# A two-layer feature-interaction tower: layer 0 in three fp32r products a tile, far pairs two strips at a time

**Trace summary.** The page is one execution under the profiler, slowest core; times in us unless marked ns, Lnnn a source line. Parts: engine busy times, 40 slices in busy tenths (PEclk is TensorE's granted clock), DMA queues, the critical chain, the costliest instruction groups (busy, mean ns, idle before and its releaser), DMA issues.

```text
span 901.0 us, 13302 instructions
## 1 busy us (share of the span) xinstructions
PE 861.1 (96%) x3462; PEld 648.7 (72%) x3462; DVE 752.1 (83%) x2296; ACT 658.2 (73%) x2199; POOL 723.0 (80%) x452
## 2 busy tenths in 40 slices
PE   0589999999999999999999999999999999999998
PEld 0247777777777777777777777777777777777863
DVE  0328899888999999888998989888988989889882
ACT  2167788777877788777877777777887778777832
POOL 6749998888888888888888888888877777777750
PEclk9899999999999999999999999999999999999999
DMA  7850432206320342306230243306320152200000
GB/s 186 189 112 4 112 81 46 59 4 155 71 70 4 78 92 58 71 3 156 69 71 3 51 107 71 71 4 146 79 57 13 23 129 68 68 1 1 1 1 0
DMA packets 41329, 58.32 MB, mean 65 GB/s; under 512 B 22052, under 2 KB 29572, under 8 KB 37157
## 3 DMA queue, kind: packets, MB, share of 16 engines
q1 hardware_dynamic: 36677, 54.88, 26.3%
q0 software_dynamic: 4096, 2.11, 1.8%
q10 hardware_dynamic: 480, 0.49, 0.2%
HBM read 54.29 MB, written 3.15 MB: 64 GB/s over the span
## 4 chain that ended last, share of the span: by engine, by line
PE 94%; POOL 2%; DMA 1%; DVE 1%; issue 1%; ACT 1%; ACTq 0%; SPq 0%
PE vec_sums L648 13%; PE vec_sums L649 13%; PE act_sums L648 13%; PE vec_sums L650 13%; PE act_sums L650 13%; PE act_sums L649 13%; PE ps L638 13%; POOL emb L241 2%; DMA x_shift<-x_rows 1%; PE ps L642 1%; PE vec_sums L737 1%; DVE cur L565 1%; PE act_sums L732 0%; PE ps L631 0%; ACT scaled L405 0%
## 5 line engine op out<-in xcount | busy, mean ns | idle before, releaser
L405 ACT ACTIVATE scaled<-act_sums,xs 128x128 f32<-128x128 f32 x2048 | 585.0, 370 | 172.9 <-PE act_sums L650 172.3
L565 DVE SCALAR_TENSOR_TENSOR cur<-vec_sums,xs,cur 128x128 f32<-128x128 f32 x1920 | 522.5, 340 | 36.4 <-PE vec_sums L650 35.0
L253 POOL TENSOR_TENSOR scaled<-scaled 128x1024 f32<-128x1024 f32 x192 | 461.3, 2403 | 101.5 <-ACT scaled L405 95.3
L648 PE MATMUL vec_sums<-w_lo,cur_hi 128*128 128x512 f32 x512 | 250.9, 490 | 0.4 <-DVE cur L565 0.4
L648 PE MATMUL act_sums<-w_lo,cur_hi 128*128 128x512 f32 x512 | 202.0, 394 | 1.9 <-DVE cur_lo L521 1.5
L649 PE MATMUL vec_sums<-w_hi,cur_hi 128*128 128x512 f32 x512 | 200.2, 391 | 0.0
L650 PE MATMUL vec_sums<-w_hi,cur_lo 128*128 128x512 f32 x512 | 200.1, 391 | 0.0
L650 PE MATMUL act_sums<-w_hi,cur_lo 128*128 128x512 f32 x512 | 200.1, 391 | 0.0
L649 PE MATMUL act_sums<-w_hi,cur_hi 128*128 128x512 f32 x512 | 199.7, 390 | 0.0
L241 POOL DMA_INDIRECT emb<-table,ids_sb x128 | 123.8, 967 | 34.3 <-issue 24.8
L638 PE MATMUL ps<-z,w 128*128 128x512 f32 x256 | 134.6, 610 | 7.3 <-DVE z L508 7.3
(11 more groups left out here) (65 smaller groups left out, 310.4 us busy)
## 6 DMA issues: line engine op xcount, KB each, us to landing
x_shift<-x_rows SPq DMA_DIRECT2D x128, 256.0 KB, 4.8
x_four<-x_rows SPq DMA_DIRECT2D x124, 64.0 KB, 2.9
x_shift<-x_rows SPq DMA_DIRECT2D x93, 64.0 KB, 5.1
x_rows<-xt SPq DMA_DIRECT2D x21, 128.0 KB, 2.2
emb<-table,ids_sb POOLq DMA_INDIRECT x128, 2.4
scaled<-w SPq DMA_DIRECT2D x4, 512.0 KB, 6.4
wt<-W_top SPq DMA_DIRECT2D x2, 512.0 KB
x_rows<-xt SPq DMA_DIRECT2D x3, 96.0 KB, 2.1
```

The source lines that it names most:

```text
L253: nc.gpsimd.tensor_tensor(total, total, halves[:, n], ALU.add).then_inc(part_added, 1)
L405: last = nc.scalar.activation(scaled[:, p % 2, q, e % 2, i * MAPS:(i + 1) * MAPS], act_sums[:, j % ACT_BANKS, i * MAPS:(i + 1) * MAPS], AC ...
L565: nc.vector.scalar_tensor_tensor(out=cur1[:, c % 2, e, :], in0=vec_sums[:, unit % VEC_BANKS, i * MAPS:(i + 1) * MAPS], scalar=factor(c, QU ...
L648: nc.tensor.matmul(bank, hi, w1_lo[:, maps], start=True, stop=False)
```

**Starting point.**

| | before |
|---|---|
| time, median of 3 | 899.31 us |
| the profiled execution: its time / its span | 902.83 / 901.0 us |
| TensorE busy | 861.1 us (96%) |
| VectorE busy | 752.1 us (83%) |
| GpSimd busy | 723.0 us (80%) |
| ScalarE busy | 658.2 us (73%) |
| mean of GpSimd's 128x1024 additions (192 of them) | 2403 ns |
| mean of ScalarE's rounding copy, 128x1024 and 96x512 | 1044 and 622 ns |
| VectorE's group of eight 128x128 chain steps | 2.15 us |
| chain of waits: the first four fp32 tiles of layer 0, from 39.38 us | 6.75 us |
| chain of waits: the DMA of `x_shift` ahead of them, from 30.44 us | 7.64 us |

**Reference program.**

```python
e = stack([tbl_f[ids[:, f]] for f in range(32)], axis=1)      # 512 x 32 fields x 32 dims
x0 = prev = e
for W in (filter_0, filter_1):                                # 32*32 x 128, 32*128 x 128
    z = einsum('bhd,bmd->bhmd', x0, prev).reshape(b, h*m, d)
    prev = relu(einsum('bpd,pn->bnd', z, W[0]));  outs.append(prev)
z = concatenate(outs, axis=1).sum(-1)                         # 512 x 256
h = concatenate([z, dense_ctx], axis=1)
y = relu(relu(h @ W_top1 + b_top1) @ W_top2 + b_top2) @ W_top3
```

**Patch.** Strips 2 to 31 hold each of the four tiles as a rounded part and a remainder: ScalarE makes `z_hi` (two copies of 128x1024 a strip), VectorE `z_lo` (two subtractions of 128x1024), and TensorE takes three fp32r matmuls where one fp32 matmul stood. Strips 0 and 1 stay as they were. The far pairs of two strips share one tile of 96 rows (`x_far`, `z_far`, `far`), whose weights are zero for the other strip's rows, so its loads, product, copy and subtraction come once in two strips; its product reads SBUF alone, where it read `ps_four` before. GpSimd's sums of 128x1024 are made in two pieces of 128x512, each of which waits for its own quad. Step numbers of layer 0's parts move. At the beginning the first two strips are turned and stored together instead of the first alone, the loads of strip 0 end before those of strip 1 are issued, 8 warming matmuls stand where 5 stood, and layer 0 of strip 1 comes later among the first quads.

```diff
@@ constants
-WARMING = 5
+WARMING = 8
+FIRST_TILE_SLOTS = (11, 12, 13, 14)
-POOL_STEPS = 5
+POOL_STEPS = 8
-TILE_SLOTS = (7, 8, 10, 11)
-FAR_SLOT = 13
+TILE_SLOTS = (10, 11, 12, 13)
+FAR_SLOT = 14
+Z_HIGH_SLOTS = (5, 9)
@@ gpsimd, add_pair
                 for n in range(1, QUAD):
-                    pool.wait_ge(act_scaled, HALF * p + 2 * n + 2)
-                    if n > 1:
-                        pool.wait_ge(part_added, POOL_STEPS * p + n - 1)
-                    nc.gpsimd.tensor_tensor(total, total, halves[:, n], ALU.add).then_inc(part_added, 1)
+                    for blk in range(2):
+                        pool.wait_ge(act_scaled, HALF * p + 2 * n + blk + 1)
+                        if n > 1:
+                            pool.wait_ge(part_added, POOL_STEPS * p + 2 * (n - 2) + blk + 1)
+                        nc.gpsimd.tensor_tensor(total[:, blk], total[:, blk], halves[:, n, blk],
+                                                ALU.add).then_inc(part_added, 1)
@@ scalar
+            def z_high(a, piece):
+                act.wait_ge(z_ready, PIECES * a + piece + 1)
+                act.wait_ge(l0_done, a)
+                nc.scalar.copy(z_hi[:, near[piece]], z[:, near[piece]]).then_inc(z_hi_ready, 1)
@@ vector
+            def z_low(a, piece):
+                dve.wait_ge(z_hi_ready, PIECES * (a - PLAIN) + piece + 1)
+                if a > PLAIN:
+                    dve.wait_ge(l0_done, a)
+                nc.vector.tensor_tensor(z_lo[:, near[piece]], z[:, near[piece]], z_hi[:, near[piece]],
+                                        ALU.subtract).then_inc(z_lo_ready, 1)
+            def far_product(g):
...
+                nc.vector.tensor_tensor(z_far[:], x_far[:, g % 2, 0], x_far[:, g % 2, 1],
+                                        ALU.mult).then_inc(z_far_ready, 1)
@@ vector, step
-                        if m < PIECES:
-                            product(a + 2, m)
-                        if m == 4:
-                            far_low(a + 2)
-                        if m == 6:
+                        if m in (0, 2):
+                            product(a + 2, m // 2)
+                        if m == 1 and a % 2 == 0:
+                            far_product((a + 2) // 2)
+                        if m in (3, 4) and a + 2 >= PLAIN:
+                            z_low(a + 2, m - 3)
+                        if m == 5 and a % 2 == 0:
+                            far_low((a + 2) // 2)
+                        if m == 7:
                             take_cur0(a + 2)
                             add(acc0, acc0_done, a + 2, ps0[:])
@@ tensor, layer1
-                nc.tensor.matmul(ps0[:], w0[:, t, :], z[:, 1 + t, :], start=(t == 0), stop=False)
+                if a < PLAIN:
...
+                else:
+                    pe.wait_ge(z_lo_ready, PIECES * (a - PLAIN) + t // 2 + 1)
+                    nc.tensor.matmul(ps0[:], w0_lo[:, t, :], z_hi[:, t, :], start=(t == 0), stop=False)
+                    nc.tensor.matmul(ps0[:], w0_hi[:, t, :], z_hi[:, t, :], start=False, stop=False)
+                    nc.tensor.matmul(ps0[:], w0_hi[:, t, :], z_lo[:, t, :], start=False, stop=False)
@@ beginning
-            store_x(0, 0, 1, first_stored, HALVES[:FOLD])
+            store_x(0, 0, FIRST, first_stored, HALVES[:FOLD])
...
             load_near(0)
+            sp.wait_ge(shift_in[0], SHIFT_DMAS * DMA)
             load_shift(1)
```

More of the change, by code:

```diff
@@ L51 @@
 ST = 4
-FAR = 0
+FAR_ROWS = 96
+PLAIN = 2
 QUAD = 4
@@ L58 @@
 LEAD_STEP = 4
-WARMING = 5
-FAR_ROWS = 3 * FIELDS
+WARMING = 8
+FIRST_TILE_SLOTS = (11, 12, 13, 14)
+FIRST_FAR_SLOT = 15
 ACT_BANKS = 2
 VEC_BANKS = 4
-PIECES = 3
+PIECES = 2
 W1_PARTS = 4
@@ L75 @@
 FOUR_SLOT = 11
-FIRST_FOUR_SLOT = 6
+FIRST_FOUR_SLOT = 8
 DMA = 16
 def build_cin_tower(nc: bass.Bass, dense_t, ids, bases, table, w_top1, b_top1, w_top2, b_top2, w_top3,
-                    w0_wide, w0_tall, w1, identity, same_row, out):
+                    w0_wide, w0_tall, far_wide, far_tall, w1, identity, same_row, out):
     TILES = ids.shape[1]
@@ L111, in build_cin_tower @@
         w0a, w0b = sb("w0a", [P, ST, MAPS]), sb("w0b", [P, ST, MAPS])
-        w0_far_raw = sb("w0_far_raw", [3 * FIELDS, MAPS])
+        far_a, far_b = sb("far_a", [FAR_ROWS, 2, MAPS]), sb("far_b", [FAR_ROWS, 2, MAPS])
         w0 = sb("w0", [P, ST, MAPS])
-        w0_far = sb("w0_far", [3 * FIELDS, MAPS], F32R)
+        w0_hi = sb("w0_hi", [P, ST, MAPS], F32R)
+        w0_lo = sb("w0_lo", [P, ST, MAPS], F32R)
+        w0_far_raw = sb("w0_far_raw", [FAR_ROWS, 2, MAPS])
+        w0_far = sb("w0_far", [FAR_ROWS, 2, MAPS], F32R)
         w1_hi = sb("w1_hi", [P, FIELDS * MAPS], F32R)
         w1_lo = sb("w1_lo", [P, FIELDS * MAPS], F32R)
-        x_shift = sb("x_shift", [P, 2, 1 + ST, COLS])
+        x_shift = sb("x_shift", [P, 2, ST, COLS])
         x_four = sb("x_four", [P, 2, COLS])
-        z = sb("z", [P, 1 + ST, COLS])
-        far = sb("far", [3 * FIELDS, COLS], F32R)
+        x_far = sb("x_far", [FAR_ROWS, 2, 2, COLS])
+        z = sb("z", [P, ST, COLS])
+        z_hi = sb("z_hi", [P, ST, COLS], F32R)
+        z_lo = sb("z_lo", [P, ST, COLS], F32R)
+        z_far = sb("z_far", [FAR_ROWS, COLS])
+        far = sb("far", [FAR_ROWS, COLS], F32R)
         cur0_hi = sb("cur0_hi", [P, CUR, COLS], F32R)
@@ L138, in build_cin_tower @@
         bt2 = sb("bt2", [P, M2])
-        h1 = sb("h1", [P, M1, B])
-        h2 = sb("h2", [P, M2, B])
         y_sb = sb("y_sb", [1, B])
@@ L148, in build_cin_tower @@
         w1_raw = scaled[:, 1].rearrange("p q b n -> p (q b n)")
-        far_whole = z[0:3 * FIELDS, FAR, :]
+        spare = scaled[:, 0].rearrange("p q b n -> p (q b) n")
+        h1, h2 = spare[:, 0:M1, 0:B], spare[:, M1:M1 + M2, 0:B]
         last_bank = (UNITS - 1) % VEC_BANKS
@@ L167, in build_cin_tower @@
         w0_high = sem("w0_high")
+        w0_low = sem("w0_low")
+        far_summed = sem("far_summed")
         w1_high = sem("w1_high")
@@ L177, in build_cin_tower @@
         shift_in = [sem(f"shift_in{s}") for s in range(2)]
+        far_in = [sem(f"far_in{s}") for s in range(2)]
         z_ready = sem("z_ready")
+        z_hi_ready = sem("z_hi_ready")
+        z_lo_ready = sem("z_lo_ready")
+        z_far_ready = sem("z_far_ready")
         far_hi_ready = sem("far_hi_ready")
@@ L198, in build_cin_tower @@
         y_stored = sem("y_stored")
-        W0_DMAS = 2 * SHIFTS // ST + 1
+        W0_DMAS = 2 * SHIFTS // ST + 2
         TOP_DMAS = 7
         FOUR_DMAS = SHIFTS // ST
-        SHIFT_DMAS = SHIFTS // ST + FAR_ROWS // FIELDS
+        SHIFT_DMAS = SHIFTS // ST
+        FAR_DMAS = FAR_ROWS // SHIFTS
+        FIRST = 2
         STORE_DMAS = FOLD + 1
@@ L206, in build_cin_tower @@
         PART = FIELDS * MAPS // W1_PARTS
+        near = [slice(0, ST // 2), slice(ST // 2, ST)]
         def ahead(unit):
@@ L231, in turn_bank @@
         def turn_bank(first, last):
-            return act_sums[:, 0] if (first, last) == (0, 1) else ps0[:]
+            return act_sums[:, 0] if (first, last) == (0, FIRST) else ps0[:]
         block = ctx.enter_context(nc.Block())
@@ L249, in add_pair @@
                 for n in range(1, QUAD):
-                    pool.wait_ge(act_scaled, HALF * p + 2 * n + 2)
-                    if n > 1:
-                        pool.wait_ge(part_added, POOL_STEPS * p + n - 1)
-                    nc.gpsimd.tensor_tensor(total, total, halves[:, n], ALU.add).then_inc(part_added, 1)
+                    for blk in range(2):
[4 more added lines that the diff above has]
+                                                ALU.add).then_inc(part_added, 1)
                 four = total.rearrange("p b (h n) -> p b h n", n=MAPS)
-                pool.wait_ge(part_added, POOL_STEPS * p + 3)
+                pool.wait_ge(part_added, POOL_STEPS * p + 6)
                 nc.gpsimd.tensor_tensor(total[:, :, 0:2 * MAPS], total[:, :, 0:2 * MAPS],
                                         total[:, :, 2 * MAPS:4 * MAPS], ALU.add).then_inc(part_added, 1)
-                pool.wait_ge(part_added, POOL_STEPS * p + 4)
+                pool.wait_ge(part_added, POOL_STEPS * p + 7)
                 if p >= 2:
@@ L289, in load_near @@
                     rows = slice(sq * FIELDS, (sq + 1) * FIELDS)
-                    sp.dma_start(x_shift[rows, a % 2, 1:].rearrange("p t c -> p (t c)"),
+                    sp.dma_start(x_shift[rows, a % 2].rearrange("p t c -> p (t c)"),
                                  bass.AP(at.tensor, at.offset + ST * sq * COLS,
@@ L296, in load_shift @@
                 t, s = a // PER_TILE, a % 2
-                sp.wait_ge(x_stored, (t + 1) * STORE_DMAS * DMA)
-                if a >= 2:
+                if a >= FIRST:
+                    sp.wait_ge(x_stored, (t + 1) * STORE_DMAS * DMA)
                     sp.wait_ge(z_ready, PIECES * (a - 1))
@@ L305, in load_shift, with load_far @@
                 load_near(a)
[L306 to L310, removed]
+                if s == 0:
+                    load_far(a // 2)
```

(139 more changed lines are left out.)

**After the run.** Slower: a run takes 13.7% more time than it did.

The changed kernel takes 1024.45 us (median of 4 runs, 1022.07 to 1024.52), the kernel before 899.12 us beside it: a ratio of 1.137, 95% interval 1.1345 to 1.1394. The profiled execution has a span of 1022.7 us.

A forecast was written before the change was run, and what follows sets the result against it. TensorE was taken as the bound, with 23 us to save; as the path passes to VectorE and GpSimd, about 5 us over 30 strips remain, plus 1 to 4 us at the beginning: 892 us, range 877 to 909.

The forecast's parts named there:

- 0.19 us off each of 120 tiles: TensorE: three fp32r matmuls at 0.68 us replace an fp32 tile at 0.87, 23 us off TensorE in all.
- some 0.2 us more on each subtraction, also with shorter pieces: VectorE: each new subtraction of 1.22 us waits some 0.2 us more for GpSimd's addition to end.
- That the path passes to VectorE and GpSimd: Mid-kernel: the bound moves from TensorE to VectorE and GpSimd, so little of TensorE's 23 us is left.
- 25.1 us a strip: VectorE: from 23.1 us a strip to about 25.1, with two subtractions added and half the far work gone.
- Half of the far product's 0.67 us: VectorE: sharing the far product between two strips saves 0.34 us a strip.
- 2.4 us of waiting: GpSimd: the reverse wait, for VectorE's subtractions, adds up to 2.4 us a strip to its 22.6.
- six more instructions: GpSimd: six more instructions a strip, counted within its total of about 25 us while gathers last.
- the 25.5 that was forecast for all: Each strip takes 25.5 us with handovers, 0.15 to 0.2 less than before, about 5 us over 30 strips.
- The beginning: Start of the kernel: more warming and less traffic beside the first load give 1 to 4 us less.
- The strongest way to slower: GpSimd and VectorE hold each other up by over 0.5 us a strip more: 26.1 us a strip, near 908 us; slower 0.34.

**Why the prediction was wrong.**

It said 892 us, from 877 to 909; the kernel took 1024.45, 14% more than before.

**The main cause.** The change gave VectorE two subtractions a strip (`z_lo`) that read SBUF with both operands, and at the same time split GpSimd's additions so that each piece waits for the one two ahead. The six pieces of a pair then make one stream of about 7.5 us, and in strips 0 to 22 one subtraction a strip waited through that stream up to its first gap. The subtraction, 1.21 us of work, took 3.16 us in the mean and 6.86 at most; TensorE waited 92 us for it. With one operand of the subtraction read from PSUM, which makes the result wrong and leaves the amount of work as it is, every subtraction took 1.21 us and the kernel 883.93 us. With the additions made whole again it took 913.17 us. With the split alone, put into the kernel before, it took 900.85 us, as before. So neither half of the change has this cost by itself: all of the change but the split costs about 12 us net, the split alone nothing, both together 125.

**What bounds the kernel, and what TensorE saves.** The prediction took TensorE as the bound and 0.19 us off each of 120 tiles, a strip going from 25.7 to 24.9 us. Right in its mechanism: three fp32r matmuls took 0.68 us, and with the subtraction reading PSUM TensorE was busy for 119.62 of 120 us. A strip took 25.2 us there, not 24.9, and the whole kernel was 17 us faster than the kernel before beside it, beginning included.

**The step that failed: "some 0.2 us more on each subtraction, also with shorter pieces".** The prediction had seen that VectorE's SBUF-only instructions waited for GpSimd's addition to end; in the trace of before the remainder of the far tile took 682 to 2524 ns for the same work. It took the mean of that, and took it for granted that halving GpSimd's instruction halves the wait. The extra measured 1.95 us, ten times as much. In strips 0 to 22 the wait did not follow the length of one GpSimd instruction but the time until GpSimd left a gap. Before, each addition waited for the one ahead of it, and the next started about 0.14 us after it had ended; in the changed kernel the records of the pieces touch or overlap. All 23 subtractions of over 5 us ended 1.08 to 1.09 us after the GpSimd record ahead of the first gap; the one that started at 482.81 us stood 4.4 us through a stream of pieces and came in when a piece had to wait for ScalarE. With each piece waiting for the one just ahead, and nothing else altered, the longest subtraction fell from 6.86 to 2.60 us and the time from 1024.45 to 956.7 us. What stayed there, 28.3 us a strip, is in part the price of that wait, as a piece then starts 1.44 us after its neighbour, not 1.25, and in part what is left of the conflict, 0.7 us a subtraction.

The Trainium skill, page SBUF — State Buffer, section SBUF: two separate sides, says that a VectorE instruction with two SBUF inputs and a GpSimd instruction that reads SBUF exclude each other, and that whichever starts first holds the ports for its whole instruction. The traces agree: 1.21 us with one operand in PSUM, up to 6.86 with both in SBUF. The wait measured here ran through up to five GpSimd instructions and not through one.

**That the path passes to VectorE and GpSimd.** Right, but priced as a sum of busy times. VectorE was to go to 25.1 us a strip by its work; with the subtraction reading PSUM it was busy for 115.8 of 120 us, 24.3 us a strip. The work fitted. The waiting did not: strips 2 to 22 took 31.2 us each. Two terms of the sum were off besides. Half of the far product's 0.67 us was taken as saved; the product that two strips share reads SBUF alone and took 1.06 us, so 0.53 us a strip where 0.34 was reckoned. And 22.6 us of GpSimd with 2.4 us of waiting are 25.0 already, so its six more instructions stood at nothing; with the split alone GpSimd's busy time rose from 723.0 to 758.7 us, 1.1 us a strip.

**Where it happens.** The prediction had GpSimd fullest while gathers last, but gave one price to all strips. The loss lies in strips 0 to 22; strips 23 to 29 took 25.3 us each, near the 25.5 that was forecast for all. There are no gathers left there, GpSimd is less far behind ScalarE, and the subtractions take 1.2 to 2.1 us. Gaps alone do not explain this. Some pieces there do wait for ScalarE, but a subtraction also came in between two pieces whose records touch: one of 1.48 us from 846.73 us, where the next piece, from 847.09 us, was held and took 2.28 us. Why it got in there and not in the strips ahead stays open, and no run changed the gathers alone.

**The clock.** Not in the prediction. TensorE stood idle for up to 5 us at a time, and the granted clock fell to 0.952 in the mean (before 0.992): some 98 us at 1.2 GHz instead of 14, part of them idle, with matmuls starting 0.43 us apart and not 0.227. With a gap after each piece, with whole additions and with the subtraction reading PSUM, where no subtraction takes over 3.82 us, the clock was 0.998 or 1.0. How much of the 125 us is the clock's alone was not separated.

**The beginning.** Forecast 1 to 4 us less. The first four fp32 tiles took 3.77 us in place of 6.75, and the first quad for VectorE started at 58.7 us, not 63.7: 5.0 us less, a little over the forecast.

**The other side.** The strongest way to slower was named rightly, GpSimd and VectorE holding each other up, but at 0.5 us a strip and 908 us. It came to 5.5 us a strip over the kernel before, in strips 2 to 22.

**What to carry to other kernels.**

When an instruction of VectorE with both inputs in SBUF is added beside a busy GpSimd, look for the gaps in GpSimd's stream, not at its busy share: here the price was up to the whole time to the next gap. Cutting GpSimd's work into smaller pieces shortened that wait only where a gap came with each piece, and then whole additions were still faster (913.17 against 956.7 us). With one input in PSUM the subtractions' waits were gone, which was worth 140 us of 1024 in a kernel whose subtraction read the wrong numbers; whether the right operand can be kept in PSUM here was not tried. A minimum and a maximum of one instruction form that differ by a factor of three or more (0.68 and 2.52 us in the trace of before) are a warning to be sized by the maximum once the change adds more such instructions.

**What the runs showed of the hardware.**

- VectorE's instruction with two SBUF operands can wait through several GpSimd additions that follow each other directly: 23 records of 5.09 to 6.86 us for 1.21 us of work, in streams of pieces of 1.25 us. Each came in at the first gap between GpSimd's records, of 0.03 us or more (487.18 to 487.23 us in one). In the last strips it also came in where the records touch (847.09 us), so a gap was not needed every time.
- The hold works both ways: GpSimd's piece of 1.25 us took 2.19 us beside the subtraction, and its gather instruction, 0.96 us alone, took 1.95 us when a subtraction ran beside it:

```profile
459.94 1.21 DVE L551 TENSOR_TENSOR z_lo<-z,z_hi 128x1024 fp32r<-128x1024 f32 x1
```
```profile
460.04 1.95 POOL L260 DMA_INDIRECT emb<-table,ids_sb  x1
```

- An addition of 128x512 on GpSimd starts 1.25 us after the one ahead when it doesn't wait for it, and 1.44 us after it when it does.
- In the kernel before with the split alone, VectorE's far remainder waited 0.8 us more a strip and TensorE stayed full (120.00 of 120 us). The one remainder that took 6.71 us was followed by 1.43 us in which TensorE waited for VectorE.
